# Attention on one core: transposes split over two row groups, a key copy moved to ScalarE, and four engines' orders rewritten

### Which function is being tuned?

```python
q, k, v = (split_heads(x @ W) for W in (Wq, Wk, Wv))
sim = jnp.einsum('bhid,bhjd->bhij', q, k) * scale
sim = jnp.where(adjacency_mask[:, None, :, :], sim, neg)
attn = jax.nn.softmax(sim, axis=-1)
out = jnp.einsum('bhij,bhjd->bhid', attn, v)
out = merge_heads(out) @ Wo + bo
x = _layernorm(x + out)
```

### What was edited?

Every attention transpose becomes two, one for each 64 of the 128 source partitions, each against a 64 x 64 part of the identity; half a writes bank + a, 64 columns wide. The copies out of PSUM (`pt0`, `pt1`, and the two of x) put the halves together again with strided views. The halves of x go to SC0 and SC1, keys to SC0 (before WK0), V and the weighted values to WK0 (before SC0). `k_out` goes from VectorE to ScalarE. The masks are written ahead of the transposes of x, the transposes of probabilities move from the end of a stage to the next one, ahead of the scores, and ScalarE empties the weighted values before both groups of exponentials. The graph layer is not changed.

```diff
+            def transpose_half(s, bank, o, rows, a):
+                half = slice(a * HP, (a + 1) * HP)
+                return pe.transpose(psum[s][:, bank + a, o * HP:(o + 1) * HP], rows[half], ident[half, half])
...
-                transpose_rows(s, SC1, stage[s]).then_inc(xt_psum[s], 1)
+                for r in range(RG):
+                    pe.wait_ge(exp_ready[r][s], it + FREED)
+                pe.sem_inc(x_seen[s], 1)
+                for b in range(GB):
+                    for c in range(DC):
+                        for a in range(2):
+                            last = transpose_half(s, SC0, c * GB + b, stage[s][:, b, c * P:(c + 1) * P], a)
+                last.then_inc(xt_psum[s], 1)
...
-                for b in range(GB):
-                    pe.wait_ge(probs_ready[b][s], it + FULL)
+                pe.wait_ge(v_ready[s], it + FULL)
+                for r in range(RG):
+                    pe.wait_ge(probs_ready[r][s], it + FULL)
+                    pe.sem_inc(probs_seen[s], 1)
                     for h in range(H):
-                        last = pe.transpose(psum[s][:, WK0 + b, h * N:(h + 1) * N], probs[s][:, b, h, :], ident[:])
-                    last.then_inc(pt_psum[b][s], 1)
+                        last = [transpose_half(s, WK0, r * H + h, probs[s][:, r, h, :], a) for a in range(2)]
+                for a in range(2):
+                    last[a].then_inc(pt_psum[a][s], 1)
...
             def attention(now, nxt, layer, next_layer):          # TensorE
                 for s, other, ending in ((0, 1, now), (1, 0, nxt)):
+                    if ending is not None:
+                        score_masks(ending, other)
                     if nxt is not None:
                         transpose_x(nxt, s)
+                    if now is not None:
+                        transpose_probs(now, s)
                     if ending is not None:
                         scores(ending, other)
...
                     if nxt is not None:
                         project_v(nxt, s)
-                    if ending is not None:
-                        transpose_probs(ending, other)
...
+            def k_out(it, s):                                    # ScalarE
+                act.wait_ge(k_psum[s], it + FULL)
+                act.wait_ge(scores_psum[s], it + FREED)
+                act.activation(flat["k"][s], psum[s][:, SC0, :], ACT.Copy).then_inc(k_ready[s], 1)
...
                 for s, other, ending, summed in ((0, 1, now, before), (1, 0, nxt, now)):   # ScalarE
+                    if ending is not None:
+                        v_out(ending, other)
+                    if nxt is not None:
+                        split_halves_hi(nxt, s)
                     if now is not None:
                         pt1(now, s)
-                    if nxt is not None:
-                        split_hi(nxt, s, SC1)
+                        ot_hi(now, s)
                     if ending is not None:
                         exps(ending, other, 0)
-                    if now is not None:
-                        ot_hi(now, s)
-                    if ending is not None:
                         exps(ending, other, 1)
                     if nxt is not None:
                         q_out(nxt, s)
+                        k_out(nxt, s)
                     if summed is not None:
                         rstd_of(summed, other)
-                    if nxt is not None:
-                        v_out(nxt, s)
...
                     if summed is not None:                       # VectorE
                         statistics(summed, other)
+                    if now is not None:
+                        ot_lo(now, s)
                     if ending is not None:
                         normalise(ending, other, 0)
-                    if now is not None:
-                        ot_lo(now, s)
-                    if ending is not None:
                         normalise(ending, other, 1)
-                    if nxt is not None:
-                        k_out(nxt, s)
```

More of the change, by code:

```diff
@@ L153, in build, with halves @@
         SC0, SC1, WK0, WK1 = range(4)
+        HP = P // 2
+        def halves(flat_ap):
+            return flat_ap.rearrange("p (g a i) -> p a g i", a=2, i=HP)
         x_mid = nc.dram_tensor("x_mid", [B, N, D], F32, kind="Internal").ap()
@@ L186, in build @@
         rcp_ready = [sems(f"rcp{b}_ready") for b in range(GB)]
+        x_seen, probs_seen = sems("x_seen"), sems("probs_seen")
         probs_ready = [sems(f"probs{b}_ready") for b in range(GB)]
@@ L502, in project_qk @@
                 project_t(s, WK1, WQ).then_inc(q_psum[s], 1)
-                project_t(s, WK0, WK).then_inc(k_psum[s], 1)
+                project_t(s, SC0, WK).then_inc(k_psum[s], 1)
             def project_v(it, s):
@@ L507, in project_v, with score_masks @@
                 pe.wait_ge(ot_lo_ready[s], it + FREED)
-                project_rows(s, SC0, xt[s], WV).then_inc(v_psum[s], 1)
-            def scores(it, s):
+                project_rows(s, WK0, xt[s], WV).then_inc(v_psum[s], 1)
+            def score_masks(it, s):
                 pe.wait_ge(mask_ready[s], it + FULL)
-                pe.wait_ge(q_ready[s], it + FULL)
                 pe.wait_ge(k_ready[s], it + FULL)
-                pe.wait_ge(v_ready[s], it + FULL)
                 pe.wait_ge(y_ready[s], it + FREED)
@@ L519, in scores @@
                               mask_add[s][:].unsqueeze(1).to_broadcast([P, DC, GB, N]), start=True, stop=True)
+            def scores(it, s):
+                pe.wait_ge(q_ready[s], it + FULL)
                 for c in range(DC):
@@ L546, in weighted_values @@
                             v = b * D + (c * RG + r) * DH
-                            last = pe.matmul(psum[s][r * DH:(r + 1) * DH, SC0, o:o + N], v_rows[s][:, v:v + DH],
+                            last = pe.matmul(psum[s][r * DH:(r + 1) * DH, WK0, o:o + N], v_rows[s][:, v:v + DH],
                                              probs_t[s][:, r, c * GB + b, :], start=True, stop=True)
@@ L741, in _ @@
             credit(act, xt_hi_ready, v_ready, *exp_ready, pt_ready[1], ot_hi_ready, log_ready, rstd_ready,
-                   m_ready, sq_ready, ss_log_ready, inv_norm_ready, out_t_ready, q_ready, gt_ready[1])
+                   m_ready, sq_ready, ss_log_ready, inv_norm_ready, out_t_ready, q_ready, k_ready, gt_ready[1])
             def split_hi(it, s, bank):
@@ L747, in split_hi, with split_halves_hi @@
                 act.activation(xt[s][HI][:].rearrange("p c n -> p (c n)"), psum[s][:, bank, :], ACT.Copy) \
+                   .then_inc(xt_hi_ready[s], 1)
+            def split_halves_hi(it, s):
+                act.wait_ge(xt_psum[s], it + FULL)
+                act.wait_ge(v_psum[s], it + FREED)
+                act.activation(halves(xt[s][HI][:].rearrange("p c n -> p (c n)")),
+                               psum[s][:, SC0:SC0 + 2, 0:GB * P].rearrange("p a (g i) -> p a g i", i=HP), ACT.Copy) \
                    .then_inc(xt_hi_ready[s], 1)
@@ L758, in v_out @@
                 act.wait_ge(o_psum[s], it + FREED)
-                act.activation(v_rows[s][:], psum[s][:, SC0, :], ACT.Copy).then_inc(v_ready[s], 1)
+                act.activation(v_rows[s][:], psum[s][:, WK0, :], ACT.Copy).then_inc(v_ready[s], 1)
             def exps(it, s, b):
                 act.wait_ge(max_ready[b][s], it + FULL)
-                act.wait_ge(pt_psum[b][s], it + FREED)
+                act.wait_ge(pt_psum[1][s], it + FREED)
                 for h in range(H):
@@ L771, in pt1 @@
                 act.wait_ge(pt_psum[1][s], it + FULL)
-                act.activation(probs_t[s][:, 1].rearrange("p h i -> p (h i)"), psum[s][:, WK1, :], ACT.Copy) \
+                act.activation(halves(probs_t_all[:, s, 0])[:, 1], psum[s][:, WK1, :].rearrange("p (g i) -> p g i", i=HP),
+                               ACT.Copy) \
                    .then_inc(pt_ready[1][s], 1)
@@ L777, in ot_hi @@
                 act.wait_ge(wo_psum[s], it + FREED)
-                act.activation(ot[s][HI][:].rearrange("p c n -> p (c n)"), psum[s][:, SC0, :], ACT.Copy) \
+                act.activation(ot[s][HI][:].rearrange("p c n -> p (c n)"), psum[s][:, WK0, :], ACT.Copy) \
                    .then_inc(ot_hi_ready[s], 1)
@@ L922, in _ @@
             credit(dve, xt_lo_ready, *max_ready, *rcp_ready, *probs_ready, pt_ready[0], ot_lo_ready, y_ready, bn_ready,
-                   mv_ready, n_ready, k_ready, *gate_ready, gt_ready[0], scale_step, scaled_ready)
+                   mv_ready, n_ready, *gate_ready, gt_ready[0], scale_step, scaled_ready)
             def split_lo(it, s, bank):
@@ L929, in split_lo, with split_halves_lo @@
                    .then_inc(xt_lo_ready[s], 1)
[L931 to L934, removed]
+            def split_halves_lo(it, s):
+                dve.wait_ge(xt_hi_ready[s], it + FULL)
+                dve.tensor_tensor(halves(xt[s][LO][:].rearrange("p c n -> p (c n)")),
```

(14 more changed lines are left out.)

### Where does the old version spend its time?

How to read it: one execution, slowest core, us unless ns; L and a number is a source line. 1 busy time by engine, 2 the same in 40 slices (tenths; PEclk the granted TensorE clock), 3 DMA queues, 4 the chain that set the end, 5 groups by cost and what they waited for, 6 DMA issues and landing times.

```text
span 2926.8 us, 87166 instructions
## 1 busy us (share of the span) xinstructions
PE 2840.7 (97%) x29612; PEld 2560.9 (87%) x29612; DVE 2132.8 (73%) x6042; ACT 1930.4 (66%) x7425; POOL 809.3 (28%) x1357
## 2 busy tenths in 40 slices
PE   8999999999999999999999999979999999999997
PEld 7999999989999999989999999968888888888886
DVE  5777777777777777777777777747777777777776
ACT  4556556556556556555655655638888888888886
POOL 2322322322332332332232232211222222222222
PEclk9999999999999999999999999989999999999998
DMA  2111111112111111122111111111111111111111
GB/s 75 55 59 53 55 59 53 56 59 70 53 58 56 53 58 56 53 60 75 53 57 57 53 57 57 53 46 53 55 54 55 56 56 56 56 56 56 55 54 37
DMA packets 231533, 164.67 MB, mean 56 GB/s; under 512 B 79312, under 2 KB 231504, under 8 KB 231504
## 3 DMA queue, kind: packets, MB, share of 16 engines
q1 hardware_dynamic: 231504, 164.31, 18.7%
HBM read 97.14 MB, written 67.11 MB: 56 GB/s over the span
## 4 chain that ended last, share of the span: by engine, by line
PE 94%; DVE 2%; ACT 2%; issue 1%; DMA 0%; ACTq 0%; POOL 0%; POOLq 0%; DVEq 0%; SPq 0%
PE psum L464 53%; PE psum L525 7%; PE psum L547 7%; PE psum L535 6%; PE psum L651 5%; PE psum L659 4%; PE psum L472 3%; PE psum L518 3%; PE psum L643 2%; PE psum L623 2%; DVE xt_lo L927 2%; ACT xt_hi L747 1%; PE psum L682 1%; ACT probs_all L854 0%; PE psum L586 0%
## 5 line engine op out<-in xcount | busy, mean ns | idle before, releaser
L765 ACT ACTIVATE probs_all<-psum,neg_max 128x128 f32<-128x128 f32 x1536 | 546.5, 381 | 328.6 <-DVE neg_max L939 328.6
L464 PE MATMUL psum<-xt_hi,w_hi 128*128 128x256 f32 x2304 | 500.5, 299 | 41.6 <-DVE xt_lo L927 41.6
L385 POOL TENSOR_SCALAR x_new<-y_sum,neg_mean,rstd 128x256 f32<-128x256 f32 x512 | 311.5, 616 | 590.5 <-ACT rstd L787 590.5
L464 PE MATMUL psum<-xt_hi,w_lo 128*128 128x256 f32 x2304 | 462.4, 282 | 0.0
L464 PE MATMUL psum<-xt_lo,w_hi 128*128 128x256 f32 x2304 | 462.2, 282 | 0.0
L464 PEld LDWEIGHTS psum<-xt_hi,w_hi 128*128 128x128 f32 x2304 | 351.9, 189 | 97.7 <-ACT xt_hi L747 53.2
L854 ACT ACTIVATE probs_all<-psum,neg_max 128x128 f32<-128x128 f32 x1024 | 365.8, 390 | 21.6 <-DVE neg_max L1060 21.6
L759 ACT ACTIVATE v_rows<-psum 128x512 f32<-128x512 f32 x192 | 114.8, 598 | 389.8 <-PE psum L464 389.8
L464 PEld LDWEIGHTS psum<-xt_lo,w_hi 128*128 128x128 f32 x2304 | 355.9, 189 | 0.0
L464 PEld LDWEIGHTS psum<-xt_hi,w_lo 128*128 128x128 f32 x2304 | 355.1, 189 | 0.0
L765 ACT ACTIVATION_READ_ACCUMULATOR probs_all<-psum,neg_max 128x1 f32 x1536 | 339.0, 221 | 0.0
(11 more groups left out here) (99 smaller groups left out, 6584.8 us busy)
## 6 DMA issues: line engine op xcount, KB each, us to landing
x_mid<-x_new SPq DMA_DIRECT2D x192, 256.0 KB, 2.1
stage<-x_mid SPq DMA_DIRECT2D x192, 256.0 KB, 2.6
stage<-in_x SPq DMA_DIRECT2D x64, 256.0 KB, 2.6
x_keep<-x_mid SPq DMA_DIRECT2D x64, 256.0 KB, 2.7
out<-x_new SPq DMA_DIRECT2D x64, 256.0 KB, 2.1
mask_words<-in_adj SPq DMA_DIRECT2D x256, 32.0 KB, 2.2
raw_w<-in_attn_w SPq DMA_DIRECT2D x3, 1024.0 KB, 5.7
raw_w<-in_gcn_w SPq DMA_DIRECT2D x1, 1024.0 KB, 5.8
```

Source lines behind the costliest of these rows:

```text
L385: last = pool.tensor_scalar(x_new[s][:, b * D:(b + 1) * D], y_sum[s][:, b * D:(b + 1) * D], neg_mean[s][:, b:b + 1], rstd[s][:, b:b + 1], ...
L464: last = pe.matmul(dst, left[a](c), right[b](c), start=(k == 0), stop=(k == n - 1))
L765: last = act.activation(probs[s][:, b, h, :], psum[s][:, SC0 + b, h * N:(h + 1) * N], ACT.Exp, bias=neg_max[s][:, b * H + h:b * H + h + 1] ...
```

### What were the times without the change?

| what | value |
|---|---|
| three runs, median (lowest to highest) | 2928.45 us (2922.9 to 2930.23) |
| the profiled execution, its own time | 2928.63 us |
| its span | 2926.8 us |
| busy: TensorE, VectorE, ScalarE, GpSimd | 97%, 73%, 66%, 28% |
| chain that ended last, TensorE's share | 94% |
| 20 to 1950 us (attention): busy TensorE, VectorE, ScalarE | 1914.05, 1387.68, 1139.41 of 1930 us |
| granted TensorE clock in that stretch | 1.00 |

### What did the forecast say?

TensorE was taken to bound attention; 0.5 us from transposes and about 0.1 from the gap, less 0.05 for tight copies, gave 0.55 us x 192 = 106 us, shaded to 90: forecast 2838 us, range 2795 to 2940.

### What happened to the run time?

Faster: a run takes 5.0% less time than it did.

The changed kernel takes 2781.39 us, median of four runs (2776.33 to 2782.32), against 2925.68 us for the kernel before on the same chip (four runs). The ratio is 0.9504, 95% interval 0.9482 to 0.9525: faster by 144 us.

What follows compares the result with a forecast made beforehand.

Steps and rivals of the forecast that it cites:

- TensorE sets the stage: In attention TensorE sets the time, busy 99% of each stage; cheaper transposes shorten it unless another engine comes late.
- the forecast's 10.05 us: Length of an attention stage in the kernel before, taken as 1930 us / 192.
- Twelve transposes get 0.5 us cheaper: Attention transposes split into pairs over two row groups: twelve pairs save 12 x 41 ns = 0.5 us a stage.
- the fear that the stationary load sets the time: Strongest way to slower: 128-column stationary load sets transpose time, pairs cost 136 ns, 62 us added, 2990 us; slower 0.15.
- 68 ns for a pair: Attention transposes: a pair streaming 64 columns takes 68 ns, range 55 to 85, against 109 ns for a whole transpose.
- The gap ahead of the output projection: Emptying weighted values on ScalarE ahead of the exponentials may close this small gap, about 0.1 us a stage.
- 0.05 us for tight copies: Copies of transposed probabilities have only the scores' 1.09 us before weighted values need them; 0.05 us a stage counted.
- 16 us for switching between row groups: Discount on the summed gain for switching costs between row groups, shading 106 us to 90 us.

### Why was the prediction wrong: the mechanism held, three terms were mis-sized?

The kernel took 2781 us. The forecast was 2838 us, in a range from 2795 us up.

The main cause of the gain is that TensorE, which sets the time of attention, got 0.78 us less to do or to wait for in nearly each of its 192 stages (9.974 to 9.197 us). Two parts of the change carry it. Undoing the halves alone takes the changed kernel from 2781 to 2883 us: 101 us are the halves'. Emptying the weighted values early, put alone into the kernel before, takes it from 2923 to 2882 us: 41 us are that order's. Together that is 142 us of the 144 measured. The shares depend on what stands already: the changed kernel with the weighted values emptied late takes 2853 us, 70 us less than the kernel before, and the early emptying on top of it is worth 71 us.

- **TensorE sets the stage: right.** Its share of the chain stayed 94%, and what was taken off its work or its waits showed in the stage: 0.56 us by the halves, 0.22 us by the early emptying. The stage before was 9.97 us from masks to masks, though, not the forecast's 10.05 us, which divided a stretch longer than the 192 stages.
- **Twelve transposes get 0.5 us cheaper: right, 0.52 us by the timeline** (1.31 to 0.79 us), and 0.56 us by the stages with and without halves. The reason given, that the streamed columns set the cost and row groups overlap, agrees with the runs. With all halves in one row group single halves stand 62 ns apart and the kernel takes 2921 us; with two groups sixteen halves take 0.49 us, 31 ns each. A whole transpose with half the stationary columns still takes 109 ns, so the fear that the stationary load sets the time, with 2990 us, has no ground. The forecast had 68 ns for a pair; a pair of the probabilities takes 62 ns, one of x 75 ns on average. The 68 ns were half of 136 ns for a pair of scores, and that reading was too high: inside their group pairs of scores start 112 ns apart, and the rest of the 1.09 us passes at the two ends of the group, next to instructions of 128 partitions. The Trainium skill, "TensorE: Matmul & The Clock Gate", section "The mechanism" in Part 3, says that tiles in distinct row groups run at the same time; this agrees with 31 ns against 62.
- **The gap ahead of the output projection, "about 0.1 us": the first failing term.** It was 0.22 us, 41 us in all and not 19. The kernel before alternates between a stage that loses 0.14 us there and one that loses 0.29 us, and part of the loss is the slow start behind the wait (0.31 us to the second product instead of 0.24), not the hole itself. In the changed kernel the old order costs even more, 71 us.
- **0.05 us for tight copies: the second.** Nothing was lost: from the last instruction of the scores to the first of the weighted values 0.20 us pass in both kernels (1006.82 to 1007.02 us after, 1007.37 to 1007.57 us before).
- **16 us for switching between row groups: the third.** This term rested on no row, and no such cost shows. Halves issued in blocks of four of one group switch less often and do not make the kernel faster (2788 us).

The three terms make some 48 us, most of the 54 us by which the gain was forecast too small; the first (22 us too small) and the third are each larger than the 14 us by which the time fell below the range.

With whole transposes all new orders together gave 2883 us, no more than the one early emptying: the key copy's move to ScalarE and the masks' and transposes' new places bring nothing net there. They may still be needed to make room for the halves, which take two banks; the halves without these moves were not tried.

At the first change of layer the changed kernel loses 1.3 us (13.02 against 11.68 us for that stage). There TensorE waits 2.25 us, instead of 1.27, for VectorE's copy of the transposed probabilities, which stands behind the split of the next weights, and the clock granted behind this wait was 0.59. At the second change of layer the wait is 2.25 us again, the clock is 1.00, and the stage takes 11.51 us against 11.63. So the 1.3 us go with the clock; the longer wait alone leaves 0.12 us of the 0.78 us that other stages gain. Why the wait grew was not tested.

### What carries over to other kernels?

Where TensorE is the bound and transposes of fp32 rows take a visible share, split them over two row groups: here it paid only through the overlap of the groups, and cost time when all sat in one (2921 against 2883 us with whole transposes). Look for an operand that is made late by an order rather than by load: moving the output copy ahead of the exponentials was worth 41 us with no other edit. When you sum a forecast, measure a wait in several consecutive stages, restart included, read the cost of an instruction from inside its group and not from the group's whole length, and leave out discounts that no row shows.

### What did the runs show of the hardware?

In the changed kernel the two halves of a transpose, one in each row group, start within 4 ns of each other, and the next two 62 ns later; with all halves in one group single halves stand 62 ns apart. Instructions of different row groups do not only run side by side when they alternate: with blocks of four from one group and four from the other the transposes took the same 0.30 and 0.50 us. And they may start out of the program's order: with all halves in one group an instruction of the scores started at 1004.70 us, ahead of a transpose at 1004.75 us that stands before it in the program. The Trainium skill, "TensorE: Matmul & The Clock Gate", section "The mechanism", says "MATMULs are pc-monotone in start AND end"; in start this trace differs, and the measurement decides.

Where instructions of 64 partitions follow ones of 128, some 0.09 us more pass. The two mask products take 0.53 or 0.54 us where instructions of 64 partitions follow, and 0.44 us where whole transposes do; eight whole transposes take 0.96 us ahead of the scores, and 0.88 us ahead of more transposes. Both kernels make this change once in a stage, so it is no part of the gain.

After the wait of 2.25 us at the first change of layer the granted clock fell. The windows of the kernel after around this wait, and behind the same wait at the second change, are these (us, then busy time of TensorE, weight loads, VectorE, ScalarE, GpSimd, then the clock, DMA share and GB/s):

```profile
596.00:600.80 4.80, 2.61 (x45) 1.95 (x44) 4.33 (x4) 1.72 (x3) 4.38 (x4) 1.00 0.20 60
600.80:605.00 4.20, 4.14 (x29) 3.81 (x30) 3.82 (x11) 2.60 (x14) 0.19 (x1) 0.59 0.38 99
605.00:609.00 4.00, 4.00 (x36) 4.00 (x36) 1.89 (x4) 2.27 (x9) 1.17 (x3) 1.00 0.00 0
...
1193.20:1197.40 4.20, 4.13 (x42) 3.96 (x43) 4.06 (x11) 2.99 (x16) 0.19 (x1) 1.00 0.36 99
```

The windows of the kernel before around its own wait of 1.27 us:

```profile
645.00:648.30 3.30, 2.03 (x23) 1.41 (x21) 3.27 (x4) 1.09 (x2) 0.99 (x1) 1.00 0.58 156
648.30:652.50 4.20, 4.13 (x40) 3.76 (x40) 3.97 (x10) 2.94 (x15) 0.19 (x1) 1.00 0.12 44
```

A clock of 0.59 is mostly the lower of the two levels, 1.2 GHz and not 2.4; in 4.2 us TensorE ran 29 matmuls instead of 42 behind the same wait at the second change, where the granted clock was 1.00. So a wait of that length does not always bring the fall about; what decides it stays open.
